# Query-major attention in a fused transformer block: scores formed once, probabilities turned on TensorE, dequantization work rescheduled

## The diff under test

Scores are formed once, query-major (at most 1024 keys for 128 queries). One VectorE pass per query tile adds the mask (bf16, in SBUF), negates, takes the minimum for the row and writes the result to SBUF. ScalarE takes the exponential there in place and gets the row sums with it. TensorE transposes the probabilities in 128x128 blocks (12 per head) into PSUM, VectorE copies one and ScalarE two pieces of 512 columns per head to SBUF, and the values product runs once per group with four heads in four column tiles of 32. Reciprocals of the sums are spread by small products with the identity. The key-major scores, the mask products, the turning of the maxima and the columns of ones go. Heads are loaded into two slots in place of three. `WEIGHT` changes: QKV events 2.6 to 3.2, attention events in sum from 233 to 42 (from the weights and the counts of events), the others as before; dequantization pieces go with the weights' shares.

```diff
-WEIGHT = {"heads": 0.0, "ones": 10.0, "ln_turn": 1.0, "v": 2.6, "k": 2.6, "q": 2.6, "max": 0.56, "max_turn": 0.6,
-          "scores": 0.56, "values": 0.72, "out_products": 2.6, "out_sums": 4.0, "out_norm": 4.0, "x2_turn": 3.0,
+WEIGHT = {"ln_turn": 1.0, "v": 3.2, "k": 3.2, "q": 3.2, "heads": 0.0, "first_heads": 8.0, "scores": 0.3, "prob_turn": 0.2,
+          "values": 0.6, "out_products": 2.6, "out_sums": 4.0, "out_norm": 4.0, "x2_turn": 3.0,
           "turn": 0.9, "gate_up": 2.6, "down": 1.3}
 LAST_TURNS = 6
@@ -189,52 +189,44 @@
         follow += [("v_out", c, u)] if kind == "v" else [(kind + "_hi", c, u), (kind + "_out", c, u)]
...
-    add("heads", 0)
-    add("values_in", 0)
...
+    for g in range(HEAD_SLOTS):
+        add("heads", g)
+        add("values_in", g)
+    add("first_heads")
+    def turned(m, pieces):
+        for x in pieces:
+            add("prob_turn", m, x)
+        for x in pieces:
+            add("prob_out", m, x)
+    for m in range(HEADS + 2):
+        g, i = divmod(m, G4)
+        if m < HEADS:
+            add("scores", m)
+            add("peak", m)
+        if 0 < m <= HEADS:
+            turned(m - 1, (0, 1))
+        if m < HEADS:
+            add("exp", m)
+        if 0 < m <= HEADS:
+            turned(m - 1, (2,))
+        if g > 0 and i == 0:
+            add("inverse", g - 1)
+            if g + 1 < HG:
+                add("heads", g + 1)
+        if g > 0 and i == 1:
+            add("values", g - 1)
+            if g + 1 < HG:
+                add("values_in", g + 1)
+        if 0 < g < HG and i == 2:
+            for e in ("inverse_out", "finish", "att_hi", "att_lo"):
+                add(e, g - 1)
+    add("scores_done")
+    last = [(e, HG - 1) for e in ("inverse_out", "finish", "att_hi", "att_lo")]
...
-INVERTS = OWN // P
-HEAD_SLOTS = 3
-MAX_UNITS = 3 * G4
+HEAD_SLOTS = 2
...
     q_hi_dram, q_lo_dram, k_hi_dram, k_lo_dram, v_dram, dq_dram = scratch
-    SUM_ROWS, ALL_ROWS = 3 * HD + 2, 3 * HD + 4
+    SUM_ROWS = 3 * HD + 2
     ROWS, BACK, SPLIT = 3, 5, 4
+    UNIT, PROBS, TURNED = 3, 2, 5
...
-            probs = sb("probs", [P, 4, 2, OWN], F32)
-            neg_max = sb("neg_max", [P, G4, 3], F32)
-
-            v_ones = sb("v_ones", [P, 2, TT, 2 * P], F32)
-            sums, inv_sum, weighted = (sb(n, [P, OWN], F32) for n in ("sums", "inv_sum", "weighted"))
+            probs = sb("probs", [P, PROBS, UNIT * CH], F32)
+            probs_t = sb("probs_t", [P, TURNED, UNIT * CH], F32)
+            neg_max, sums = sb("neg_max", [P, PROBS, OT], F32), sb("sums", [P, 2, G4, OT], F32)
+            inv_sum, inv_rows = sb("inv_sum", [P, 2, G4, OT], F32), sb("inv_rows", [P, OWN], F32)
+            v_in_use = sb("v_in_use", [P, 2, TT, P], F32)
...
-        SCORE_BANKS, MAX0, MAX_BANKS, OUT = (0, 1, 5), 2, 2, 4
+        SCORES, TURN_BANK, TURN_BANKS, OUT = 0, 3, 2, 5
         HEAD_LOADS = 16 * 8
+        TAKER = "DAA"
+        def taken(m, x, e):
+            return m * TAKER.count(e) + TAKER[:x + 1].count(e)
+        def wait_taken(eng, m, x):
+            e = TAKER[x]
+            wait(eng, prob_out[e], taken(m, x, e))
...
+        def key_block(i_slot, t, first, count):
+            return probs_t[:, i_slot, :].rearrange("p (b q) -> p b q", q=P)[:, t + first * KEY_TILES:t + (first + count - 1)
+                                                                            * KEY_TILES + 1:KEY_TILES, :]
+        KEY_TILES = CH // P
...
-                        wait(sp, scored, (g - HEAD_SLOTS + 1) * 2 * TT)
+                        wait(sp, scored, (g - HEAD_SLOTS + 1) * OT * G4)
                         for to, r, src in ((qs, 0, q_hi_dram), (qs, 1, q_hi_dram), (qs, 2, q_lo_dram),
                                            (ks, 0, k_hi_dram), (ks, 1, k_lo_dram), (ks, 2, k_hi_dram)):
                             sp.dma_start(to[r * HD:(r + 1) * HD, s, :, :].bitcast(F32),
                                          src[g].rearrange("(i r) t -> r i t", r=HD)).then_inc(heads_in[s], 16)
-                        sp.dma_start(ks[3 * HD:ALL_ROWS, s, :, :].bitcast(F32),
-                                     alibi[g * G4:(g + 1) * G4].rearrange("i r t -> r i t")).then_inc(heads_in[s], 16)
+                        sp.dma_start(ks[3 * HD:SUM_ROWS, s, :, :].bitcast(F32),
+                                     alibi[g * G4:(g + 1) * G4, 0:2].rearrange("i r t -> r i t")).then_inc(heads_in[s], 16)
...
-                    elif e == "max":
-                        g, u = at
-                        s, n, (i, b) = g % HEAD_SLOTS, MAX_UNITS * g + u, divmod(u, 3)
-                        if u == 0:
+                    elif e == "scores":
+                        m = at[0]
+                        g, i = divmod(m, G4)
+                        s = g % HEAD_SLOTS
+                        if i == 0:
                             pe.wait_ge(heads_in[s], HEAD_LOADS * (g // HEAD_SLOTS + 1))
                             if g == 0:
-                                masks.wait_made(pe)
                                 for unit in range(UNITS - PAIRS_QKV, UNITS):
                                     freed(pe, unit)
-                            else:
-                                pe.wait_ge(max_placed, g)
...
+                        for o in range(OT):
+                            wait(pe, masked, OT * (m - 1) + o + 1)
+                            for keys in range(o + 1):
+                                op = nc.tensor.matmul(k.psum[:, SCORES + o + keys, :], qs[0:SUM_ROWS, s, i, o * P:(o + 1) * P],
+                                                      ks[0:SUM_ROWS, s, i, keys * CH:(keys + 1) * CH], start=True, stop=True)
+                            op.then_inc(scored, 1)
+                    elif e == "prob_turn":
+                        m, x = at
+                        n = UNIT * m + x
+                        pe.wait_ge(exped, OT * m + min(x, 1) + 1)
+                        if n >= TURN_BANKS:
+                            wait_taken(pe, *divmod(n - TURN_BANKS, UNIT))
+                        for b in range(KEY_TILES):
+                            op = nc.tensor.transpose(k.psum[:, TURN_BANK + n % TURN_BANKS, b * P:(b + 1) * P],
+                                                     probs[:, m % PROBS, x * CH + b * P:x * CH + (b + 1) * P], k.ident[:, :])
+                        op.then_inc(prob_turned, 1)
+                    elif e == "values":
                         g = at[0]
-                        pe.wait_ge(max_lo, g + 1)
-                        for n in range(G4 * OT):
...
+                        pe.wait_ge(v_in[g % 2], 16 * (g // 2 + 1))
+                        for taker in "AD":
+                            pe.wait_ge(prob_out[taker], taken(G4 * g + G4 - 1, UNIT - 1, taker))
+                        wait(pe, att_ready, g)
+                        for t in range(TT):
+                            first, count = (0, 2) if t < KEY_TILES else (1, 1)
+                            for i in range(G4):
+                                rows_of = slice(i * HD, (i + 1) * HD)
+                                op = nc.tensor.matmul(k.psum[rows_of, OUT, first * P:OWN], v_in_use[:, g % 2, t, rows_of],
+                                                      key_block((G4 * g + i) % TURNED, t, first, count),
+                                                      start=t == 0, stop=t == TT - 1)
                         op.then_inc(used, 1)
+                        pe.wait_ge(inv_ready, g + 1)
+                        for o in range(OT):
+                            for i in range(G4):
+                                op = nc.tensor.matmul(k.psum[i * HD:(i + 1) * HD, OUT, OWN + o * P:OWN + (o + 1) * P],
+                                                      inv_sum[:, g % 2, i, o:o + 1].broadcast_to([P, HD]), k.ident[:, :],
+                                                      start=o == 0, stop=o == OT - 1)
+                        op.then_inc(inv_turned, 1)
...
-                    elif e == "max_place":
+                    elif e == "exp":
+                        m = at[0]
+                        s = m % PROBS
+                        for o in range(OT):
+                            act.wait_ge(masked, OT * m + o + 1)
+                            wait(act, inv_ready, m // G4 - 1)
+                            part = probs[:, s, o * CH:(2 * o + 1) * CH]
+                            nc.scalar.activation(part, part, ACT.Exp, bias=neg_max[:, s, o:o + 1], scale=-1.0,
+                                                 accum_out=sums[:, m // G4 % 2, m % G4, o:o + 1]).then_inc(exped, 1)
+                    elif e == "inverse_out":
                         g = at[0]
-                        act.wait_ge(max_turned, g + 1)
-                        rows_of = k.psum[0:4, MAX0:MAX0 + 2, :].rearrange("p a b -> p (a b)")
...
+                        act.wait_ge(inv_turned, g + 1)
                         wait(act, att_ready, g)
-
-                        for i in range(G4):
-                            h, j = divmod(i, 2)
```

(116 more changed lines are left out.)

77 lines of the change are left out of this document (removed).

## The computation

```python
B, S, D = 2, 1024, 1024                 # heads 32, head size 32, F = 2752
q, k, v = split(layernorm(x) @ w_qkv.T + b_qkv)
scores = q @ k.T / sqrt(32) + slope[h] * (key - 1023)        # ALiBi
scores = where(query >= key, scores, -1e9)
attn = softmax(scores) @ v
x = x + layernorm(attn @ w_out.T + b_out)
dq(w) = CODE[searchsorted(bounds, w / blockmax)] * blockmax   # blocks of 64
h = silu(n @ dq(w1).T) * (n @ dq(w2).T)                       # n = layernorm(x)
x = x + layernorm(h @ dq(w3).T)
```

## The kernel as it stood

| | before |
|---|---|
| measured, median of 3 | 1082.06 us (1079.12 to 1083.63) |
| profiled execution: its own time | 1082.48 us |
| its span, slowest core | 1080.4 us |
| TensorE busy, share of span | 953.6 us, 88% |
| VectorE busy | 783.9 us, 73% |
| ScalarE busy | 771.1 us, 71% |
| mean granted TensorE clock | 0.937 of full speed |
| summing of planes (L541), ScalarE's and VectorE's | 215.9 us and 189.2 us busy on TensorE |
| chain that ended last | TensorE 73%, VectorE 12%, issue 5%, ScalarE 4% |

### Its profile

One profiled execution on the slowest core, in us unless ns is written; L12 is line 12 of the kernel. 1 busy time (PEld: TensorE's weight loads), 2 busy tenths in 40 slices (PEclk: granted clock), 3 DMA queues, 4 the chain that ended last, 5 costly groups with the idle time before them and its releaser, 6 DMA issues.

```text
span 1080.4 us, 21936 instructions; the slowest of 8 cores (1069.6 to 1080.4 us)
## 1 busy us (share of the span) xinstructions
PE 953.6 (88%) x8545; PEld 691.1 (64%) x8576; DVE 783.9 (73%) x1174; ACT 771.1 (71%) x914; POOL 246.5 (23%) x368
## 2 busy tenths in 40 slices
PE   2779999999994699899899887928999999989995
PEld 2668887676773255555455454616888888877774
DVE  8867756566665588788789774896786787776734
ACT  3546567676687199979889887847877897867731
POOL 2212222222113122222223221341222222222100
PEclk9889999999998599899899887968999999999998
DMA  7625544656677957737745325427655565634440
GB/s 223 181 62 139 150 120 139 195 156 195 180 211 159 228 154 174 169 99 158 155 113 160 99 59 157 156 59 237 184 182 156 172 194 168 195 120 150 143 137 39
DMA packets 75143, 165.51 MB, mean 153 GB/s; under 512 B 7776, under 2 KB 29984, under 8 KB 75040
## 3 DMA queue, kind: packets, MB, share of 16 engines
q1 hardware_dynamic: 75040, 164.11, 54.5%
HBM read 113.22 MB, written 50.86 MB: 152 GB/s over the span
## 4 chain that ended last, share of the span: by engine, by line
PE 73%; DVE 12%; issue 5%; ACT 4%; DMA 3%; another core or an unknown queue 1%; POOL 1%; DVEq 0%; SPq 0%; ACTq 0%; POOLq 0%
PE psum L950 34%; PE psum L541 18%; PE psum L945 7%; PE psum L1058 5%; DVE nf_dve_plane L515 4%; PE psum L1036 4%; DMA w_raw<-in_wqkv 2%; PE psum L1072 2%; PE psum L1011 2%; DVE neg_max L1313 2%; ACT nf_act_plane L505 1%; PE psum L1020 1%; DVE stats_parts L374 1%; ACT weighted L1177 1%
## 5 line engine op out<-in xcount | busy, mean ns | idle before, releaser
L505 ACT ACTIVATE nf_act_plane<-nf_raw,bounds 128x1024 fp8e4<-128x1024 f32 x528 | 575.0, 1146 | 140.1 <-PE psum L541 134.8
L515 DVE TENSOR_SCALAR nf_dve_plane<-nf_raw 128x1024 f16<-128x1024 f32 x462 | 326.1, 743 | 0.7 <-POOL nf_raw L471 0.7
L471 POOL TENSOR_TENSOR nf_raw<-nf_raw,nf_inv 128x1024 f32<-128x1024 f32 x66 | 126.3, 1913 | 673.9 <-DVE nf_inv L465 673.8
L541 PE MATMUL psum<-nf_act_plane,steps 64*64 64x512 f16 x2112 | 215.9, 399 | 9.1 <-ACT nf_act_plane L505 4.6
L541 PE MATMUL psum<-nf_dve_plane,steps 64*64 64x512 f16 x1848 | 189.2, 399 | 0.7 <-DVE nf_dve_plane L515 0.6
L556 DVE SCALAR_TENSOR_TENSOR nf_dq<-psum,nf_top_turned 128x1024 f32<-128x1024 f32 x66 | 79.5, 1205 | 98.5 <-PE psum L541 98.3
L1379 DVE TENSOR_TENSOR f_lo<-psum,f_hi 128x1024 fp32r<-128x1024 f32 x66 | 80.4, 1218 | 52.6 <-ACT f_hi L1201 52.6
L484 POOL TENSOR_SCALAR nf_top_turned<-nf_top 64x8 f32<-64x8 f32 x264 | 100.6, 381 | 32.6 <-POOL nf_raw L471 13.9
L541 PEld LDWEIGHTS psum<-nf_act_plane,steps 64*64 64x64 f16 x2112 | 64.3, 111 | 67.1 <-issue 18.1
L1201 ACT ACTIVATE f_hi<-psum 128x1024 fp32r<-128x1024 f32 x66 | 67.2, 1017 | 52.5 <-PE psum L945 52.5
L1313 DVE TENSOR_REDUCE neg_max<-psum 128x1 f32<-128x512 f32 x96 | 64.5, 677 | 53.4 <-remote 33.5
(11 more groups left out here) (104 smaller groups left out, 1604.3 us busy)
## 6 DMA issues: line engine op xcount, KB each, us to landing
nf_raw<-in_w SPq DMA_DIRECT2D x66, 512.0 KB, 5.0
dq_dram<-nf_dq SPq DMA_DIRECT2D x132, 256.0 KB, 3.4
back<-dq_dram SPq DMA_DIRECT2D x66, 512.0 KB, 4.3
w_raw<-in_wqkv SPq DMA_DIRECT2D x24, 512.0 KB, 6.3
ks<-k_hi_dram SPq DMA_DIRECT2D x16, 512.0 KB
rows<-in_x SPq DMA_DIRECT2D x8, 512.0 KB, 6.0
v_dram<-v_part SPq DMA_DIRECT2D x16, 256.0 KB, 3.6
k_hi_dram<-k_hi SPq DMA_DIRECT2D x8, 512.0 KB, 3.0
```

Source lines behind the costliest of these rows:

```text
L471: self.nc.gpsimd.tensor_tensor(blocks, blocks, self.inv[:, s, :].unsqueeze(2).broadcast_to([P, NB, QB]), ALU.mult).then_inc(self.scaled, 1)
L505: self.nc.scalar.activation(signs, self.raw[:, n % self.RAW, :], ACT.Sign, bias=self.bounds[:, b:b + 1], scale=-UNTIE if b < ZERO else UNT ...
L515: self.nc.vector.tensor_scalar(self.dve_plane[:, q % self.BY_DVE, :], self.raw[:, n % self.RAW, :], BOUNDS[b], STEP_VALUE[b], ALU.is_le if ...
L541: op = self.nc.tensor.matmul(self.psum[self.half(c), self.BANK + r, :], self.steps[self.half(r), self.bound(*at), :], plane[self.half(r), ...
```

## Forecast, written ahead of the run

TensorE was taken to bound QKV and FFN and nearly attention, with ScalarE next. Attention -137, QKV +63 and later stages +43 us, with less idle elsewhere, gave about -34 us: 1048 us, range 1015 to 1088.

## On the chip

New time over old: 0.966, so faster.

The kernel takes 1045.5 us after the change, median of its runs, against 1080.9 us before (median of four, one more than stood above): the ratio is 0.966 (95% interval 0.964 to 0.969), 3.4% faster. One of its four runs, at 1107.6 us, fell into the chip's slower state and isn't in the ratio.

What follows compares the result with a forecast made beforehand.

Steps and rivals of the forecast that it cites:

- TensorE work would fall by about 60 us: Attention on TensorE: removed products worth some 140 us after overlap, less added transposes, values product and inverses; net about 60 us.
- turned probabilities, values product and inverses: TensorE work added in attention: 384 transposes 51 us, values in four column tiles 23 us, inverses about 4 us.
- Planes would cost QKV 63 us and the later stages 43: About 86 of 330 pieces leave attention, 51 to QKV and about 35 behind it, adding 63 and 43 us there.
- The price of 1.23 us a piece: TensorE time for each piece of planes, (215.9+189.2)/330, used for what QKV and later stages gain.
- Attention would fall from 297 to 160 us, 5 us a head: Attention, about 297 us before, was taken at 5 us a head, 160 us; its term in the sum is -137.
- a flat allowance for the chain: In attention, scores, maximum, exponential, turning and copies are short of buffers; 5 us a head taken against 100 to 120 us loads.
- ScalarE was said to change little: Attention apart from planes: copies of turned probabilities replace copies of sums, reciprocals and placing of maxima; little change on ScalarE.
- the heads' loads: In attention, loads of heads have fewer microseconds to hide in; no separate size given.
- The sum, -34 us: Whole kernel: -137 + 63 + 43 = -31, with a little less TensorE idle elsewhere about -34 us.
- a slower kernel: Rival: sparse TensorE work lowers attention's clock, heads over 6.5 us, attention 210 us or more, kernel 1100 us; slower 0.13.
- the clock would be lower than 0.92 in attention: Granted TensorE clock in attention below 0.92, assumed within the 5 us a head; no separate size given.

## Afterwards

### Why the prediction was right, and where steps of it missed

The main cause of the measured 3.4%: TensorE has far less to do in attention for the same result, and planes leave attention, so that ScalarE doesn't hold it up. TensorE's busy time in attention fell from 281 to 143 us, and ScalarE's from 264 to 136. It needs both. The rewritten attention with the old spread of planes took 1081.4 us, and there ScalarE was busy 89% of attention. The old attention with the new spread took 1123.2 us, both together 1045.5, against 1081 to 1083 before. With 21 pieces of planes in either, the rewritten attention takes 200.6 us and the old one 270.8.

**TensorE work would fall by about 60 us: right in sum, but not in its terms.** Busy time fell from 953.6 to 888.3 us, by 65. In attention alone, with the same 110 pieces of planes, it fell from 281.0 to 222.4, by 59. What was added was taken too small: turned probabilities, values product and inverses were forecast at 51, 23 and 4 us and took 71.0, 27.1 and 4.9 as groups, 25 us more. Part of this may hide in overlap. The rest was made up by what went, where the forecast left out that the 96 score products that stay would fall from 50.6 to 38.5 us. It wasn't taken apart further, so that the sum fits is in part luck.

The turned probabilities took 71.0 us and not 51: the instruction's mean is 331 ns against 278 for the turns of weight tiles, at a granted clock of 0.80. The Trainium skill ("TensorE: Matmul & The Clock Gate", Part 4: PE-mode transpose) gives some 275 ns for one in a kernel's context, from bf16 blocks; the median of 273 ns here, of f32 blocks, agrees.

The values product took 27.1 us, near the 23 forecast, but by another way: it was taken for half the matmuls, and there are as many as before (512 instructions in both traces), with 1.2 times the columns. Its busy time is 0.36 of before and not 0.3. Stationary tiles of 32 columns lie side by side in fours where those of 64 did in pairs; the Trainium skill ("TensorEngine Tiling (Array Packing)", When to Use Tiling) says the same, 4 against 2 column tiles, which would halve the time at best. With 1.2 times the columns that makes 0.6 of before, an estimate. What brings it to 0.36 is not shown. The weight loads are a candidate: 110 ns now for 32 contiguous columns, and 214 before for 64 columns read with a stride of 4.

**Planes would cost QKV 63 us and the later stages 43: too high, 46 and 31.** The price of 1.23 us a piece came from adding two rows of the profile (215.9 and 189.2 us of TensorE) whose instructions alternate and overlap. Taken together the two are busy 255.8 us, 0.78 us a piece for 330 pieces (the sum over all stages before, of this line alone):

```profile
sum 1056.00, PE 255.80 PEld 108.98; mean PE 42.63 PEld 18.16
```

The measured price over QKV, for 53 more pieces, is 46/53 = 0.87 us.

**Attention would fall from 297 to 160 us, 5 us a head: too hopeful, 315 to 201, 6.3 us a head.** Two parts. The stretch of before was taken too short: it lasts 315 us from the first product for the maxima to the first output product. And the forecast took the engines' loads, 100 to 120 us each (measured: TensorE 143, ScalarE 136, VectorE 118), with a flat allowance for the chain. ScalarE was said to change little, and its work other than planes rose from 70 to 98 us in attention. But no engine is full: the busiest, TensorE, works 71% of the 201 us. At least 22 us of the chain's cost are a matter of order: the third turning of a head waits for VectorE's copy of the first, which stands behind the next head's mask passes, and the next scores stand behind that turning. With ScalarE making that copy and VectorE the third, and the engines' work nearly unchanged, attention fell from 200.6 to 178.2 us and the kernel from 1045.5 to 1023.5. TensorE's waits for copies fell by 20.9 us. Without any planes in attention the same exchange took it from 170.3 to 154.0. The forecast also named the heads' loads, with less time to hide in. TensorE waited for them once in attention, 10.1 us (12.9 before), and three times, 20.4 us, in that shortest attention of 154.0. The remaining length was not taken apart.

**The sum, -34 us (measured -37 by the spans), was right by luck, since these two errors offset each other**: attention gave 23 us less than forecast and the added planes cost 29 us less. The same too high price of a piece stood in the way to a slower kernel: 6.5 us a head was said to give 1100 us, and at the measured 6.3 us a head it takes 1045.5.

**That the clock would be lower than 0.92 in attention: right**, 0.80 in a stretch with TensorE busy 71%, where it had been 0.90 with 89%. The engine alternates there between bursts and waits. It may be part of the price of turnings and scores, and no run here separates it. The old attention with few planes shows it with TensorE fuller: busy 243 of 271 us, at 0.78.

**What the prediction did not see:** the planes left in the new attention were dear. A piece costs 1.44 us there and about 0.9 elsewhere. With the last 21 pieces moved out too, the kernel took 1030.6 us, attention 170.3.

### What to carry to other kernels

Work taken off the busiest engine pays only as far as the next one allows: rewrite and rebalance have to be priced together, and a two by two comparison shows it (0.997, 1.036 and together 0.966). Before adding rows of a profile, see if their instructions alternate; two groups that overlap must be priced by their common busy time. Idle time in a chain of waits isn't free room: with no engine full, a piece of planes cost 1.2 to 1.5 us in the new attention and about 0.9 outside it. And two copies exchanged between two engines, with hardly any work saved, were worth 22 us.

### What the runs showed of the hardware

- The same matmuls took longer where the granted clock was lower: with 89 pieces of planes moved out of the old attention, the mean clock there went from 0.90 to 0.78 and a key-major score product from 346 to 378 ns.
- An exponential on ScalarE that also gives a row's sum is followed by a readout instruction of 190 ns; 64 of them took 12.2 us. On VectorE the readout of the minimum took 82 ns, 5.3 us in all.
- VectorE's pass over PSUM and a bf16 mask with minimum took 1220 ns for 1024 columns and 687 ns for 512, as long as the plain maximum before it (677 ns for 512).
